# Exponentials one and a half groups behind the maxima, and the later stages of a batch half a group earlier

**Profiler page.** The page is one execution under the profiler, slowest core; times in us unless marked ns, Lnnn a source line. Parts: engine busy times, 40 slices in busy tenths (PEclk is TensorE's granted clock), DMA queues, the critical chain, the costliest instruction groups (busy, mean ns, idle before and its releaser), DMA issues. The chain is left out here.

```text
span 1940.8 us, 27858 instructions
## 1 busy us (share of the span) xinstructions
PE 1611.5 (83%) x8676; PEld 1116.5 (58%) x8677; DVE 865.4 (45%) x2069; ACT 815.4 (42%) x1767; POOL 372.6 (19%) x346
## 2 busy tenths in 40 slices
PE   5778888988987988997997988728999999999900
PEld 4656554554554554554553433217999999999900
DVE  4124375466566566566676677340111101101158
ACT  1343436545455545555555446402333333333302
POOL 1012111101301301301302120241222122122234
PEclk8989999998998998998997879858999999999955
DMA  6102322122222222212121321185666666666453
GB/s 169 44 22 76 81 74 68 50 75 70 68 72 78 63 72 78 64 61 56 53 77 55 98 80 46 35 294 166 182 177 186 185 173 186 189 173 183 114 173 97
DMA packets 113997, 206.93 MB, mean 107 GB/s; under 512 B 17232, under 2 KB 65616, under 8 KB 113904
## 3 DMA queue, kind: packets, MB, share of 16 engines
q1 hardware_dynamic: 97440, 176.69, 29.0%
q0 software_dynamic: 16464, 29.08, 7.3%
HBM read 154.59 MB, written 50.59 MB: 106 GB/s over the span
## 5 line engine op out<-in xcount | busy, mean ns | idle before, releaser
L794 DVE TENSOR_REDUCE mx<-ps 128x1 f32<-128x512 f32 x512 | 329.2, 684 | 224.6 <-PE ps L482 221.9
L661 ACT ACTIVATE probs<-ps 128x512 f32<-128x512 f32 x512 | 277.7, 596 | 202.1 <-PE ps L490 195.0
L1144 PEld LDWEIGHTS ps<-xTe,w 128*128 128x128 f32 x2304 | 270.8, 193 | 5.4 <-issue 1.8
L1144 PE MATMUL ps<-xTe,w 128*128 128x128 f32 x2304 | 271.5, 276 | 1.2 <-ACT xTe L1168 1.2
L1154 PE MATMUL ps<-w,heT 128*128 x1152 | 260.5, 379 | 0.0
L1197 DVE TENSOR_TENSOR ye<-ps,b 128x256 f32<-128x256 f32 x72 | 30.6, 425 | 480.5 <-PE ps L1154 480.5
L1154 PEld LDWEIGHTS ps<-w,heT 128*128 128x128 f32 x1152 | 213.3, 190 | 26.2
L490 PE MATMUL ps<-qst,kst 64*128 64x512 f32 x512 | 169.3, 532 | 40.5 <-ACT probs L661 40.5
L482 PE MATMUL ps<-kst,qst 64*128 64x512 f32 x512 | 160.4, 459 | 45.9 <-DVE mx L794 42.8
L1216 POOL DMA_INDIRECT x_all<-ye,xrow x72 | 112.2, 1559 | 434.7 <-DVE ye L1200 419.5
L490 PEld LDWEIGHTS ps<-qst,kst 64*128 64x128 f32 x512 | 64.1, 195 | 218.3 <-issue 122.8
(11 more groups left out here) (217 smaller groups left out, 2008.6 us busy)
## 6 DMA issues: line engine op xcount, KB each, us to landing
w<-in_L_ffn_W_dram SPq DMA_DIRECT2D x72, 1024.0 KB, 5.6
xin<-in_x_dram SPq DMA_DIRECT2D x32, 512.0 KB, 3.5
qst<-qk_parts SPq DMA_DIRECT2D x192, 64.0 KB
kst<-qk_parts SPq DMA_DIRECT2D x192, 64.0 KB
xrow<-xs SPq DMA_DIRECT2D x72, 136.0 KB
qk_parts<-qkhi SPq DMA_DIRECT2D x32, 256.0 KB, 2.1
qk_parts<-qklo SPq DMA_DIRECT2D x32, 256.0 KB, 2.2
w<-in_L_ffn_W_dram POOLq DMA_DIRECT2D x8, 1024.0 KB, 13.7
```

Of the source, the lines that this page charges most:

```text
L661: fn(probs[:, n // 4 % 2, n % 4, :], full(act, key), ACT.Exp, scale=HD ** -0.5).then_inc(drain_sem(key), 1)
L794: v.tensor_reduce(mx[:, g % 2, qt, head:head + 1], full(dve, key), AX_X, ALU.max).then_inc(drain_sem(key), 1)
L1144: ins = mm(pH[j][:, f, :], w1[:, r % WRING, kc, f * P:(f + 1) * P], xTe[j][:, kc, :], start=kc == 0, stop=kc == KC - 1)
```

**Timings so far.**

| | before |
|---|---|
| time, median of 3 runs | 1943.02 us |
| the profiled execution: time, span | 1942.62 us, 1940.8 us |
| PE busy | 1611.5 us (83%) |
| DVE busy | 865.4 us (45%) |
| ACT busy | 815.4 us (42%) |
| first and last "max" matmul (L482) start | 223.0 us, 1224.8 us |
| first and last "exp" matmul (L490) start | 282.3 us, 1256.6 us |

**Task.**

```python
q = (x @ Wq + bq).reshape(bsz, seq, H, HD).transpose(0, 2, 1, 3)      # 8 batches, seq 512, H 16, HD 16
k = (x @ Wk + bk).reshape(bsz, seq, H, HD).transpose(0, 2, 1, 3)
...                                                                    # v as well, then rotary positions on q and k
scores = jnp.einsum('bhqd,bhkd->bhqk', q, k) / sqrt(HD)
attn = jax.nn.softmax(scores, axis=-1)
ao = jnp.einsum('bhqk,bhkd->bhqd', attn, v)
ao = ao.transpose(0, 2, 1, 3).reshape(bsz, seq, d)
x1 = _layernorm(x + ao @ Wo + bo, g1, be1)
gate_probs = jax.nn.softmax(x1 @ Wg + bg, axis=-1)
topk_p, topk_i = jax.lax.top_k(gate_probs, K)                          # K 2 of E 8 experts
...                                                                    # experts: gelu(x1 @ W1 + b1) @ W2 + b2, weighted
return _layernorm(x1 + moe_out, g2, be2)
```

**Patch.** The exponentials and values of a group stand 1.5 units behind its maxima in the list, where they stood 2. The turn of the result (avT), the stages of TAIL and the scatters stand 0.5 earlier. All other stages keep their times.

```diff
+LAG = 1.5
...
-TAIL = (("h3in", 3.50), ("bo", 4.00), ("aoT", 0, 6.60), ("aoT", 1, 6.66), ("wo", 0, 6.78), ("wo", 1, 6.88),
-        ("ln", 3, 6.96), ("nrm", 3, 7.14), ("xT1", 0, 7.30), ("xT1", 1, 7.36), ("gate", 7.50), ("sme", 7.60),
-        ("top", 7.66), ("rank", 7.86))
+TAIL = (("h3in", 3.00), ("bo", 3.50), ("aoT", 0, 6.10), ("aoT", 1, 6.16), ("wo", 0, 6.28), ("wo", 1, 6.38),
+        ("ln", 3, 6.46), ("nrm", 3, 6.64), ("xT1", 0, 6.80), ("xT1", 1, 6.86), ("gate", 7.00), ("sme", 7.10),
+        ("top", 7.16), ("rank", 7.36))
...
-            timed.append((at + 8.05 + 0.1 * k, ("scat", b, k)))
+            timed.append((at + 7.55 + 0.1 * k, ("scat", b, k)))
...
-                timed += [(at + g + n // 2 / 8 + 0.001, ("max", b, g, n)), (at + g + 2 + n // 2 / 8, ("exp", b, g, n))]
+                timed += [(at + g + n // 2 / 8 + 0.001, ("max", b, g, n)), (at + g + LAG + n // 2 / 8, ("exp", b, g, n))]
             timed.append((at + g + 1 + 0.16, ("maxT", b, g)))
             for kt in range(TT):
-                timed.append((at + g + 2 + (kt + 2) / TT - 0.01, ("val", b, g, kt)))
-            timed.append((at + g + 3 + 0.42, ("avT", b, g)))
+                timed.append((at + g + LAG + (kt + 2) / TT - 0.01, ("val", b, g, kt)))
+            timed.append((at + g + LAG + 1.42, ("avT", b, g)))
```

**Forecast.** TensorE was taken as fullest for most of the first block, with the last two groups' exponentials paced by a TensorE-ScalarE-buffer loop. The ends' 3.7 us plus 1 to 2 us over the batches made 5 us off: 1938 us, range 1924 to 1952.

**Outcome.** New time over old: 0.9916, so faster.

The changed kernel took 1925.3 us, the median of 4 runs (1921.71 to 1931.21), against 1942.44 us (1940.41 to 1943.77) before: 17 us less, a ratio of 0.9916 with a 95% interval of 0.9888 to 0.9943. The profiled execution was the slowest of the four, 1931.21 us, and spans 1929.4 us. All lines behind the new constant have moved down by one, so L482 is now L483, L490 is L491 and L794 is L795.

A forecast was written before the change was run, and what follows sets the result against it.

The forecast's parts named there:

- the sign: Whole kernel: faster by over 0.2%, chance 0.52; within 0.2%, 0.22; slower by over 0.2%, 0.26.
- The ends together give 3.7 us: First block's two ends: half a group leaves the final drain, 6.2 us off; fitting it in earlier gives 2.5 us back.
- a pace of 3.09 us for a quarter of a group: Last two groups' exponentials, after the maxima: a loop of TensorE, ScalarE and two probability buffers sets 12.4 us per group.
- 1 to 2 us saved over all batches, an estimate by that row: Between the ends: top and rank leave the place beside the scan, where TensorE stood 4.79 us for a maximum.
- The maxima's way through memory: Slower case: list leaves 10.5 us, was 26, for the reload; mean wait 0.4 us in 32 groups, 12.8 us; 1952 us.

**Why the direction was right and the sum too small.**

The prediction was 1938 us, 5 us less than before, with a range of 1924 to 1952 that holds the measured 1925.3 us only just. It had the sign, but not the size. It gave the sign a chance of 0.52 only, and one of its two terms, the ends of the block, came out with the other sign in the profiled execution, and the other was far too small and read from the wrong stages. That the sign came right is in part luck.

**The main cause.** The 17 us come from the half unit by which the stages of TAIL (those behind the attention) moved forward, not from the shorter lag. With the shorter lag alone, those stages left at their old places, the kernel took 1953.5 us, 11 us more than before; moving them gives 28 us on top. Of these, the first part (the attention result's turn, its output product, norm and turn, with the load of the residual and GpSimd's addition of the bias to it) brings the kernel to 1932.7 us, and the gate with its exponential to 1921.1 us. Moving the last, the choice of the experts (top) and the rank, brought nothing: the medians are 4.2 us apart to its disadvantage, and the ranges of the runs overlap. Why the first part gives 21 us was not taken apart; part of it is that the output product fills the time in which the maxima are on their way through memory. From the first maximum to the last exponential, a stretch with the same 4315 matmuls in each kernel, TensorE's idle time was 121.8 us before, 122.3 us with the shorter lag alone and 98.8 us in the changed kernel. The shorter lag is what allows the first part: the attention's result is turned at 6.42 at the old lag and cannot be used at 6.10.

**"The ends together give 3.7 us."** This step failed: in the profiled execution the ends cost time. The drain behind the last maximum was to be 6.2 us shorter and the start 2.5 us longer. Measured in the changed kernel's trace, the drain is 1.6 us shorter (31.8 to 30.2 us), batch 0 is 3.3 us longer (122.0 to 125.3), and the part behind the drain 3.6 us longer (684.2 to 687.8), nearly all of it ahead of the experts' first matmul: 64.9 us from the last exponential against 61.2, of which 61.5 us at half clock against 48.2. The prediction used a pace of 3.09 us for a quarter of a group, read at full clock. In this execution the whole drain ran at half clock, at 4.53 us (1224.97 to 1229.50), as the windows table and the timeline of the changed kernel show:

```profile
1211.40:1241.60 30.20, 26.06 (x87) 7.80 (x85) 2.98 (x8) 13.92 (x26) 2.15 (x3) 0.50 0.05 16
```

```profile
1224.97 0.79 PE L491 MATMUL ps<-qst,kst 64*128 64x512 f32 x2
...
1229.50 0.79 PE L491 MATMUL ps<-qst,kst 64*128 64x512 f32 x2
```

The 0.50 behind the busy times is the granted clock, 1.2 GHz; in the kernel before it was 0.78 from the last maximum to the last exponential. In four other kernels with the shorter lag the drain took 25.9, 27.3, 27.6 and 28.2 us, at granted clocks of 0.74, 0.71, 0.69 and 0.64, still only 3.6 to 5.9 us less than before. So the lower the clock, the longer the drain, and even at its highest the 6.2 us were not reached.

**"1 to 2 us saved over all batches, an estimate by that row."** This term was much too small and stood on the wrong stages. Batches 1 to 3 became 6.4 us shorter and batches 4 to 7 11.6 us. The prediction took one wait of 4.79 us for a maximum as the sign of top and rank beside the scan. With these alone put back beside the scan in the changed kernel, it took 1921.1 us and was not slower. The wait is the end of a chain, here in the trace of the kernel before:

```profile
613.31 1.28 ACT L708 ACT_TABLE_LOAD   x1
...
614.60 1.15 ACT L708 ACTIVATE w<-w,quarter 128x1024 f32<-128x1024 f32 x1
...
615.77 1.28 ACT L729 ACT_TABLE_LOAD   x1
617.06 0.23 ACT L729 ACTIVATE gl<-gl 128x32 f32<-128x32 f32 x1
...
617.32 0.19 DVE L915 TENSOR_REDUCE gm<-gl 128x4 f32<-128x32 f32 x1 [2.12 <-ACT gl L729]
```

ScalarE loads a table for the square root (1.28 us), takes it (1.15 us), loads the exponential's table (1.28 us) and only then takes the gate's exponential; top (from 617.32) waits for it, the scan stands behind top, and the maxima behind the scan, for which TensorE stood until 626.39. It can be cut in more than one place. At the old lag, moving the gate's exponential ahead of the square root gave 1931.9 us, and moving top and rank behind the scan 1932.5 us, each some 10 us less than before, though the two were not tried together. The Trainium skill, "ScalarE: Activation LUTs", section "What ACT_TABLE_LOAD costs", has 1283 ns for a load and 1380 ns for a drain beside it, 2.66 us in all. These traces agree on the load, 1.28 us, but the next activation starts 0.02 us behind it and the load as close behind the activation before; no drain of that length is seen here.

**"The maxima's way through memory" as the way to a slower kernel.** It was the right danger. It did not reach the changed kernel, whose waits for the reload sum to 2.3 us, but with the shorter lag alone they are 8.7 us, the longest 3.6 us, and that kernel is slower. SyncE sends the maxima late as feared, behind 14 loads of the next stacks; a run with the store of x1 put behind the maxima (1957.9 us) showed that this store is not to blame. But being late does not by itself make TensorE wait: with the first part of TAIL early the rows were sent 2.2 us after they were ready, against 3.0 us with the shorter lag alone, and TensorE waited 0.28 us against 3.60, because two output products of 1.99 us each stood in between. Nor do these waits account for the 11 us. With the shorter lag alone TensorE's idle time from the first maximum to the last exponential is 0.5 us longer than before, as other waits shrank by as much, and the same matmuls are busy for 10.3 us longer, with 181.8 us of it at half clock against 152.3. Whether the waits for the reload brought on some of that half clock is not shown.

**What stays open.** The changed kernel gains 16.3 us from the first maximum to the last exponential: 23.0 us less idle time and 6.7 us more busy time for the same matmuls, with 162.5 us of it at half clock against 152.3. Less idle time does not mean less work at half clock. At the old lag, moving top and rank later took 21.1 us of idle time away and brought 9.4 us more busy time at half clock, and moving the gate's exponential earlier took 6.0 us of idle time and 12.1 us of busy time at half clock away. What decides where the clock falls was not separated, and there is one trace of each kernel. The four runs of the changed kernel differ by 9.5 us, more than those before (3.4 us); that the profiled one, the slowest, had its drain wholly at half clock fits this, and is not shown to be the reason.

**What to carry to other kernels.**

In a software pipeline kept by one ordered list, a changed lag also moves which stages of different rounds meet on each in-order engine, and that can outweigh the lag: the same lag gave 1953.5 us with the later stages left in place and 1925.3 us with them moved. Read a wait for an in-order engine back through the stages ahead of the one that is waited for, across engines, before naming its cause; here a wait for a maximum began at a table load of ScalarE, and moving two stages by a tenth of a unit took 9 us away. Before a wait that is new gets the blame for a loss, compare TensorE's idle and busy time over the same matmuls: a kernel with 8.7 us of new waits had no more idle time in all, and lost its 11 us in busy time. Check that the interval behind a round trip through memory still holds other matrix work when a lag is shortened.

**What the runs showed of the hardware.**

A small VectorE addition of two operands (128x8) ran for 0.16 us alone and 2.37 us where a GpSimd addition of 128x1024 had started 0.03 us before it: both ended 2.37 us on, within 0.03 us of each other. In batches 1 to 3 of the changed kernel it was 2.36 to 2.37 us each time; with rank at its old place, where another GpSimd addition of 128x1024 had 0.98 us left, 1.0 us. The Trainium skill, "SBUF — State Buffer", section "SBUF: two separate sides", has VectorE operations with two inputs in the state buffer and GpSimd's share a port pair, held for a whole instruction; this trace agrees for GpSimd's additions. It does not where GpSimd ran an operation on one tensor and a constant: in batch 4 of the changed kernel the same addition took 0.16 us inside such a one, with 0.38 us of it left, and others of two operands took 0.18 us with 1.8 us left.

```profile
894.45 2.79 POOL L1029 TENSOR_SCALAR w<-w 128x1024 f32<-128x1024 f32 x1 [24.77 <-ACT w L704]
...
896.85 0.16 DVE L946 TENSOR_TENSOR gl<-run,region 128x8 f32<-128x8 f32 x1
```

The long addition stands ahead of a maximum in VectorE's order, and the fourth units of batches 1 to 3, where it lies, took 37.9 us each against 34.8 to 35.0 us with top and rank at their old places. That it makes part of this difference is likely and not shown by a run of its own.

The half clock came behind idle time of TensorE here and lengthened the work that followed: a matmul of the exponentials (L490) took 496 ns at full clock and 783 ns at half clock, one of the values 598 and 1047 ns, in the mean over the kernel before. In this kernel, the 17 us ahead of 621.0 had 12.1 us of busy time at full clock, so 4.9 us without a matmul; in the 10.2 us behind it, with the wait of 4.79 us, the granted clock was 0.50, the 1.2 GHz level:

```profile
604.00:621.00 17.00, 12.12 (x70) 6.33 (x70) 8.32 (x39) 12.11 (x20) 1.09 (x1) 1.00 0.28 82
621.00:631.20 10.20, 5.41 (x12) 3.52 (x13) 9.57 (x22) 1.08 (x2) 4.30 (x2) 0.50 0.28 81
```
